# A pre-norm attention and BitNet feed-forward layer on eight cores: work moved where the phases meet, at the end and in the first tile, and a rewritten layer-norm scaling

## The edit

- `ln1_rstd` and `xln_`: ScalarE makes the negative of the mean first, and GpSimd's operation multiplies and adds where it multiplied and subtracted.
- The odd ones of the eight casts of the v weights go to GpSimd, from ScalarE.
- The scores, exponentials and transpose of step 0 and step 1 that stood in step 0 of the loop are placed ahead of the first v projection.
- Tile 1's activation scaling in the second phase (`front_max`, `front_q`, `xt`) moves from step 3 of the last attention tile to its steps 0 and 1, tile 3's from behind the W1 stage of tile 1 to block 2 in it. For that there are four `fqc` buffers.
- GpSimd's weight sums: X3 and X4 wait for the scaling of tiles 0 and 1, X7 is placed behind the W1 stage of tile 1 and waits for that of tile 3.
- The last two tiles load their residual into the other pair of buffers (`x1f`, free by then) one pair earlier, and their bias addition and all sums of the last pair stand among the last products of the pair before. The first pair's S5 comes one block earlier.

```diff
-            if i >= 24:
+            if i >= 24 or (i >= 16 and i % 2):
                 v = ts("pool", dst, wst[i % 16], 1.0, 0.0, ALU.mult, ALU.add, w)
...
             b = act(c[:, 14:15], c[:, 13:14], AF.Ln,
                     [tok("mv", t), tok("konst")], bias=c_eps)
+            n = act(c[:, 17:18], c[:, 12:13], AF.Copy, scale=-1.0)
             b = act(c[:, 15:16], c[:, 14:15], AF.Exp, [b], scale=-0.5)
-            tk["ln", t] = act(c[:, 16:17], c[:, 12:13], AF.Identity, [b],
+            tk["ln", t] = act(c[:, 16:17], c[:, 17:18], AF.Identity, [n, b],
                               scale=c[:, 15:16])
...
             tk["xln", t] = ts("pool", xln, xr[t % 5], c[:, 15:16], c[:, 16:17],
-                              ALU.mult, ALU.subtract,
+                              ALU.mult, ALU.add,
...
+        def xo(t):
+            return x1f[t % 2] if t >= nt - 2 else x1o[t % 2]
+
         def load_xo(t):
...
+            if t >= nt - 2:
+                w = [tok("xq", t)]
+            tk["xo", t] = dma("sp", xo(t), x1_d[t * T:(t + 1) * T, :],
+                              d_x1[s if t >= nt - 2 else 2 + s],
+                              [tok("spill", t)] + w)
...
         def add_bias(t):
-            x = x1o[t % 2]
+            x = xo(t)
             tk["xbias", t] = tt("pool", x, x, b2b, ALU.add,
-                                [tok("b2"), tok("xo", t), tok("S5", t // 2)])
+                                [tok("b2"), tok("xo", t), tok("S5", t // 2)
+                                 if t < nt - 2 else None])
...
         for hh in range(4):
             ex(0, hh)
+        s_pe(1)
+        ttr(1)
+        t_pe(0)
+        pt_ev(0)
+        for hh in range(4):
+            ex(1, hh)
         v_pe_first(0)
...
-            if nxt:
+            if nxt and j:
                 s_pe(j + 1)
                 ttr(j + 1)
...
-                wsum("pool", "X3", c)
+
+                wsum("pool", "X3", c, [tok("xq", 0)])
             if late:
+                if c == 0:
+                    front_max(1)
                 if c == 1:
                     load_x1(2)
+                    front_q(1)
+                    xt(1)
+                    load_x1(3)
                 if c == 2:
                     for u in range(4):
                         gelu(0, u)
                     front_pool(2)
-                if c == 3:
-                    front_max(1)
-                    front_q(1)
-                    xt(1)
-                    load_x1(3)
-                wsum("pool", "X4", c)
+                wsum("pool", "X4", c, [tok("xq", 1)])
...
         def after_first(u):
+            if u == 2:
+                front_max(3)
+                front_q(3)
...
         front_pool(3)
+        w1_stage(1, True, after_first)
         for c in range(4):
-            wsum("pool", "X7", c, [tok("V", lt, 1), tok("xq", 2)])
-        w1_stage(1, True, after_first)
+            wsum("pool", "X7", c, [tok("V", lt, 1), tok("xq", 3)])
         for r in range(4):
             tq(0, r)
         load_xo(0)
-        front_max(3)
-        front_q(3)
         xt(3)
...
             else:
-                for u in range(8):
-                    sums(p)(u)
-                first(p)
+                prod(p, "M4")
+                into(p, "M4")
...
                     store(2 * p, 1)
+                    if p == np_ - 2:
+                        add_bias(nt - 2)
+                        add_bias(nt - 1)
+                        asum(p + 1, "S1")
                 if n == "M6":
                     store(2 * p + 1, 1)
+                    if p == np_ - 2:
+                        asum(p + 1, "S6")
+                        asum(p + 1, "S2")
             store(2 * p, 0)
+            if p == np_ - 2:
+                asum(p + 1, "S7")
+                asum(p + 1, "S5")
```

More of the change, by code:

```diff
@@ L81, in _build @@
     lnc = [sb("lnc0", 18, F32), sb("lnc1", 18, F32)]
-    fqc = [sb("fqc0", 8, F32), sb("fqc1", 8, F32)]
+    fqc = [sb("fqc%d" % i, 8, F32) for i in range(4)]
     fhc = [sb("fhc%d" % i, 10, F32) for i in range(4)]
@@ L734, in load_xo @@
                  else [tok("y", t - 2, 0), tok("y", t - 2, 1)])
-            tk["xo", t] = dma("sp", x1o[s], x1_d[t * T:(t + 1) * T, :],
-                              d_x1[2 + s], [tok("spill", t)] + w)
+            if t >= nt - 2:
[3 more added lines that the diff above has]
+                              [tok("spill", t)] + w)
         b1s = [b1q] + [b1b[:, i * D:(i + 1) * D] for i in range(3)]
@@ L757, in add_bias @@
         def add_bias(t):
-            x = x1o[t % 2]
+            x = xo(t)
             tk["xbias", t] = tt("pool", x, x, b2b, ALU.add,
-                                [tok("b2"), tok("xo", t), tok("S5", t // 2)])
+                                [tok("b2"), tok("xo", t), tok("S5", t // 2)
+                                 if t < nt - 2 else None])
         def front_max(t):
-            c = fqc[t % 2]
+            c = fqc[t % 4]
             a = red(c[:, 0:1], x1f[t % 2], ALU.max,
-                    [tok("xc", t), tok("hb", t - 2, 7)], absv=True)
+                    [tok("xc", t), tok("hb", t - 4, 7)], absv=True)
             a = ts("dve", c[:, 1:2], c[:, 0:1], rstd2[:, t:t + 1], 1e-5,
@@ L944, in xhalf @@
         def xhalf(t, n):
-            return x1o[t % 2][:, n * 512:(n + 1) * 512]
+            return xo(t)[:, n * 512:(n + 1) * 512]
         def store(t, n):
@@ L1132, in _build @@
                 xln_(2)
[L1133 to L1136, removed]
+            if j:
+                t_pe(j)
+                pt_ev(j, on_act=((c == 2 and any(tasks[n][0][0] == "q"
+                                                 for n in mine))
+                                 or (late and c < 2)))
             if late and c != 2:
@@ L1239, in mid @@
             def mid(u):
-                n = {1: "S1", 2: "S6", 3: "S2", 4: "S7", 6: "S5"}.get(u)
+                n = {1: "S1", 2: "S6", 3: "S2", 4: "S7", 5 if p == 0 else 6:
+                     "S5"}.get(u)
                 if n is not None:
@@ L1286, in _build @@
                 load_x1(b + 2)
-            else:
+            elif not last:
                 load_xo(2 * p)
                 load_xo(2 * p + 1)
+            if p == np_ - 2:
+                load_xo(nt - 2)
+                load_xo(nt - 1)
             if not last:
```

## What the kernel has to compute

```python
x = x + attn(layernorm(x))        # x: (16, 2048, 1024) float32
x = x + ffn(layernorm(x))

# attn: qkv = x @ w_qkv (1024 x 3072); 16 heads of 64; causal, window 128; softmax; @ w_out
# ffn: two "bitlinear" layers, 1024 -> 4096 -> 1024, exact gelu between them
def bitlinear(x, W, b):
    w_scale = clip(mean(abs(W)), 1e-5)
    Wq = clip(round(W / w_scale), -1, 1) * w_scale            # ternary weights
    x_scale = clip(max(abs(x), axis=-1), 1e-5)
    xq = clip(round(x * 127 / x_scale), -128, 127) * x_scale / 127
    return xq @ Wq.T + b
```

## Where the time went without the edit

| | us |
|---|---|
| median of 3 runs | 1558.01 (1553.8 to 1647.04) |
| the profiled execution | 1551.37, span 1549.8 on its slowest core |
| TensorE busy in the span | 1452.4 (94%) |
| VectorE / ScalarE / GpSimd busy | 1185.9 (77%) / 936.7 (60%) / 408.8 (26%) |

### Profiler output for the unedited kernel

The page is one execution under the profiler, slowest core; times in us unless marked ns, Lnnn a source line. Parts: engine busy times, 40 slices in busy tenths (PEclk is TensorE's granted clock), DMA queues, the critical chain, the costliest instruction groups (busy, mean ns, idle before and its releaser), DMA issues.

```text
span 1549.8 us, 33889 instructions; the slowest of 8 cores (1539.4 to 1549.8 us)
## 1 busy us (share of the span) xinstructions
PE 1452.4 (94%) x11492; PEld 811.9 (52%) x11492; DVE 1185.9 (77%) x2774; ACT 936.7 (60%) x1992; POOL 408.8 (26%) x232
## 2 busy tenths in 40 slices
PE   3699999999999999979899999999999999999997
PEld 2466776666766666633344444444444444444443
DVE  2377889888788888778878777878787778778763
ACT  3567887777777767647644664465546544644560
POOL 2322224333334444866310111011101110111011
PEclk9799999999999999999999999999999999999998
DMA  9667878787875666445256336533652354346414
GB/s 292 216 164 226 232 222 237 219 230 182 216 204 149 188 191 192 110 122 125 36 133 146 64 97 143 130 66 104 150 121 65 115 150 96 74 131 150 94 38 128
DMA packets 284188, 230.52 MB, mean 149 GB/s; under 512 B 238192, under 2 KB 238320, under 8 KB 284016
## 3 DMA queue, kind: packets, MB, share of 16 engines
q1 hardware_dynamic: 279408, 211.57, 53.9%
q0 software_dynamic: 4608, 16.78, 2.7%
HBM read 137.07 MB, written 33.55 MB: 110 GB/s over the span
## 4 chain that ended last, share of the span: by engine, by line
PE 59%; DVE 14%; issue 7%; DMA 7%; ACT 5%; SPq 4%; POOL 3%; DVEq 0%; POOLq 0%; ACTq 0%
PE f L212 26%; PE av L212 11%; PE sc L212 10%; PE tB L212 5%; PE tA L212 4%; DMA stg<-w2t 3%; DVE fhc L253 3%; ACT hq L228 3%; DVE hb L245 2%; POOL xln L235 2%; SPq L198 2%; SPq L207 2%; DVE msc L483 2%; DMA wst<-wqkv 1%; ACT hbuf L228 1%
## 5 line engine op out<-in xcount | busy, mean ns | idle before, releaser
L228 ACT ACTIVATE hbuf<-hb 128x512 f32<-128x512 f32 x256 | 154.2, 623 | 242.2 <-DVE hb L245 241.8
L228 ACT ACTIVATE probs<-msc,cells 128x256 bf16<-128x256 f32 (+1 forms) x512 | 250.3, 490 | 82.6 <-DVE cells L483 82.1
L212 PE MATMUL f<-xlnT,wqkv_sb 128*128 128x128 bf16 x4096 | 257.8, 222 | 17.8 <-DMA xlnT<-xln 8.7
L212 PEld LDWEIGHTS f<-xlnT,wqkv_sb 128*128 128x128 bf16 x4096 | 239.1, 100 | 32.0 <-issue 31.8
L212 PE MATMUL sc<-W1q,xlnT 128*128 128x512 fp8e4 x1008 | 229.5, 381 | 8.9 <-DVE hb L245 8.6
L212 PE MATMUL f<-W1q,xlnT 128*128 128x512 fp8e4 x1040 | 235.6, 379 | 0.0
L253 DVE TENSOR_REDUCE fhc<-hbuf 128x1 f32<-128x1024 f32 x128 | 153.8, 1215 | 93.0 <-ACT hbuf L228 93.0
L228 ACT ACTIVATE hq<-hbuf,konst,fhc 128x1024 f16<-128x1024 f32 x128 | 157.4, 1230 | 101.4 <-DVE fhc L233 97.9
L483 DVE CUSTOM_DVE_ANT_0 msc<-sc,masks 128x256 f32<-128x256 f32 (+1 forms) x512 | 182.3, 413 | 45.2 <-PE sc L212 39.6
L235 POOL TENSOR_SCALAR xln<-xr,lnc 128x1024 bf16<-128x1024 f32 x32 | 122.5, 3829 | 281.1 <-ACT lnc L228 276.4
L235 POOL TENSOR_SCALAR xr<-xr,nmean 128x1024 f32<-128x1024 f32 x32 | 37.7, 1179 | 595.0 <-DMA xr<-x1sp 593.7
(11 more groups left out here) (103 smaller groups left out, 2015.9 us busy)
## 6 DMA issues: line engine op xcount, KB each, us to landing
stg<-w1t SPq DMA_DIRECT2D x64, 512.0 KB, 6.7
stg<-w2t SPq DMA_DIRECT2D x64, 512.0 KB, 5.8
xr<-x1sp SPq DMA_DIRECT2D x64, 512.0 KB, 5.1
xr<-xc SPq DMA_DIRECT2D x32, 512.0 KB, 4.4
x1sp<-xr POOLq DMA_DIRECT2D x32, 512.0 KB, 6.6
y<-xr SPq DMA_DIRECT2D x64, 256.0 KB, 2.9
wst<-wqkv SPq DMA_DIRECT2D x24, 512.0 KB, 17.8
wst<-wout SPq DMA_DIRECT2D x8, 512.0 KB, 20.3
```

Source lines behind the costliest of these rows:

```text
L212: return op("pe", lambda e: e.matmul(out=out, lhsT=lhsT, rhs=rhs, start=start, stop=stop), waits, sig)
L228: return op("act", lambda e: e.activation(out=out, in_=in_, func=func, **kw), waits)
```

## A guess before measuring

TensorE, 94% busy, was taken to bound the kernel nearly everywhere, so gains come from its gaps: 6 + 6 + 5 + 7 + 8 = 32 us, less 4, giving 1530 us, range 1517 to 1545.

## Timing with the edit

The edit saved 2.7% of the run time.

The changed kernel took 1513.74 us (1512.24 to 1515.19, 4 runs) against 1556.83 us of the kernel before: ratio 0.9729, 95% interval 0.9708 to 0.9751, 42 us faster. Forecast were 1530 us and a range from 1517 to 1545, so the direction was right and the gain was half as large again as forecast (42 us against 28). Medians are of all runs; ratios, and the gains in us worked out from them, leave out runs in which the cores of a die showed a lower granted clock and took longer, and as the experiment with the load first has only two runs left then, its difference is given without an interval.

A forecast was written before the change was run, and what follows sets the result against it.

The forecast's parts named there:

- The scaling: GpSimd's layer-norm normalization: 3.83 us falls to about 1.1, 2.7 us less a tile; 6 us in all.
- most tiles have slack for it: Attention phase: TensorE waits for the normalized tile a few times only, so 6 us, tile 2 at the start included.
- The start: First v projection: with half the v casts on GpSimd it ends about 6 us earlier, two softmax steps filling the wait.
- The meeting of the phases: Quantization kept apart from weight sums, about 5 us with the clock; earlier scaling of tiles 1 and 3 and S5, about 7.
- part of it given back: Meeting of the phases: VectorE, 76% busy there, now does the moved work, returning part of the about 7 us.
- The end: Last products: the 6.23 us wait for two bias additions goes and the 5.89 us product takes 3.6; 8 us.
- the sum of 28 us: Whole kernel: terms of 32 us, less 4 for gains that meet a load or VectorE right behind.

The follow-up runs named there:

- the experiment with the load first: Kernel before, slow normalization kept, one W2 load issued ahead of the normalized tile's transpose in tiles 21 to 30: 1543.5 and 1544.3 us against 1549.6 to 1551.7.

## Review

### Why the forecast was too small

The main cause of the measured outcome is the layer-norm scaling on GpSimd. Written as multiply and add, with a negated mean from ScalarE, it takes 1.19 us a tile where multiply and subtract took 3.83; put into the old kernel alone this made it 25 us faster (1.61%, interval 1.2 to 2.0%), of 42 us for the whole change.

1. The scaling. The forecast took subtract for the cause of the slow operation and a new length of about 1.1 us. Both were right: 1.19 us, and an extra operation in the old form over 704 columns still took 2.77 us. The step that failed was the next one, "most tiles have slack for it; TensorE waits for the normalized tile a few times only, so I count 6 us in all". It measured 25 us. TensorE's own waits for that tile were indeed small, 8.7 us in the whole trace, but they are the wrong list to take the size from. TensorE was idle for 21.7 us between the normalizations of tiles 4 and 31, nearly half of it in name behind VectorE's residual, which came late (on the slowest core 9.1 us, against 3.7 for the normalized tile), and with the new scaling alone 7.6 us of that were left. The chain of waits of the old kernel had the normalization with 2.2% of 1550 us, about 34 us; if every piece of it shrinks from 3.83 to 1.19 us, that is an estimate of 23 us, close to the 25.

   How the shorter operation reaches TensorE differs along the way; the following gains are means over the eight cores. Up to tile 24 it gained 9.3 us, and it gained as much (10.2) when the normalized tile came early but GpSimd was held as long as before: there the moment counts at which the tile is handed on. From tile 24 to 31 it gained 7.8 us, and only 2.1 with GpSimd held. There a ring set the pace: normalization, the transpose that SyncE may send only after it, the W2 load that stands behind the transpose in SyncE's row, the ternary tile made of that load, VectorE, the next statistics, the next normalization. In the chain between 550 and 600 us the normalization stood with 15.1% and W2 loads with 23.9%. Cutting this ring alone, with the load sent ahead of the transpose and the scaling still slow, gained 6.0 us where the order differed, 5.2 of it after tile 24. The other direction bears it out too: with the normalization put behind the next ternary tile and its load, the kernel became 30 us slower and TensorE waited 22.3 us for normalized tiles.

2. The start, v casts on GpSimd and an early softmax step: 6 us forecast, 3.6 us measured with it alone (0.2 to 6.8). The mechanism is as forecast. The first v projection starts 2.4 us sooner and takes 3.62 us and not 6.29, with the clock granted 0.97 from 40 to 60 us where it was 0.83, and the first product with v comes 5.3 us sooner.

3. The meeting of the phases: 5 + 7 us forecast, 2 us measured with these moves alone, and the interval (slower by 3 to faster by 8 us) includes no gain. The step that failed is "part of it given back", priced at no more than 4 us for the whole kernel. What the moves were to remove did go: VectorE's quantization of tile 0 fell from 4.90 us to 0.75 in the changed kernel, once GpSimd's weight sums waited for it, and TensorE's waits of 4.95 us behind it, of 3.25 us ahead of a W1 block and of 3.12 us behind the first bias addition went. What the forecast left out is where the weight sums went. They moved later in GpSimd's row and ran into VectorE's first sum for W2, which took 7.17 us for 1.22; TensorE then stood still 4.79 us and ran its next 16 matmuls in 6.32 us for 3.61. Waits of 2.19 and 1.13 us ahead of W1 blocks are new as well. On the slowest cores TensorE was idle for 18.2 us between the normalization of tile 31 and M6, the sixth W2 product of the first pair, before, and for 16.8 us after, with 2.3 us more of busy time.

4. The end: 8 us forecast, 9.9 us measured with it alone (6 to 14). The wait of 6.23 us is gone and the product behind it takes half of 7.07 us in place of 5.89.

The two misses had opposite signs, 19 us too little for the scaling and 10 too much for the meeting. That the sum of 28 us missed the measured 42 by only 14 is luck to that extent.

VectorE beside GpSimd, as the runs show it: VectorE's sum of two tiles in SBUF ended only 1.1 us after GpSimd had been through with its weight sums and two operations more, 7.17 us for 1.22. As what was left after GpSimd's last operation is nearly the sum's own length, it reads as waiting and not as running slowly. By the Trainium skill, GPSIMD Engine Reference, section 1 (Specifications), GpSimd's SBUF interfaces are "Shared with VectorE (contention with DVE instructions in a 2-port perf mode or with two SBUF inputs)". The trace agrees that the two contend, with the 7.17 us.

### What to carry to other kernels

An operation that the engine in question seldom waits for can still set the pace: before its shortening is priced by the busiest engine's waits, look at all of that engine's idle time and look for the operation in the chain of waits of several stretches, and follow what stands behind it in the in-order rows of the DMA queue and of its own engine. An operation three times as long as its neighbour on the same shape deserves a look at its form, here subtract against add with a negated operand, wherever it runs. A block of GpSimd work that is moved to free one VectorE operation has to land somewhere; check what VectorE does there. And a difference of a few us between two traces is read from all cores: by the slowest core alone the cut ring seemed to gain 1.6 us, by all eight it gained 6.0.

### What was not expected of the hardware

- GpSimd's scaling of 128x1024 float32 into bfloat16 with two scalars per partition: 3.83 us with multiply and subtract, 1.19 us with multiply and add.
- A VectorE sum with both inputs in SBUF, begun while GpSimd worked through several operations without a gap, ended only 1.1 us after the last of them: 7.17 us for 1.22, in two kernels, and 7.1 to 7.2 us on each of their eight cores. Where VectorE's sums came first, in the kernel before at 742 us, they took 1.23 and 1.47 us, and it was GpSimd's two operations beside them that took 4.13 us for 2.21.
